# Other cyclic orders on PE, DVE and ACT in the local layers of a transformer kernel, and semaphore increments dropped

### What is the reference?

```python
for i in range(DEPTH):     # 6
    x = attn_layer(shift_tokens(x), Wqkv[i], q_scale[i], k_scale[i], Wo[i]) + x
    x = ffn_layer(shift_tokens(x), ln_g[i], ln_b[i], W1[i], b1[i], W2[i], b2[i]) + x

def attn_layer(x, Wqkv, qs, ksc, Wo):
    qkv = x @ Wqkv
    q, k, v = jnp.split(qkv, 3, -1)          # 16 heads of 64
    q = l2norm(q) * qs
    k = l2norm(k) * ksc
    q = q * cos * scale + rotate_half(q) * sin * scale
    k = k * cos * inv + rotate_half(k) * sin * inv
    out = local_attention(q, k, v)           # windows of 32, each sees itself and the one before
    return out @ Wo

def ffn_layer(x, g, bln, W1, b1, W2, b2):
    xn = layernorm(x) * g + bln
    a, gate = jnp.split(xn @ W1 + b1, 2, -1) # 341 each
    return a * jax.nn.gelu(gate, approximate=False) @ W2 + b2
```

### What does the change do?

The lists of PE, DVE and ACT in the local layers are put in other orders, and begin at another point of the round; PE's reaches one half further back. RING and BEHIND follow PE's list. The jobs, their number and what they compute stay, and POOL's and the DMA queue's orders too. The five increments and their semaphores go: two a round before scores, four before weighings, three before the gates, one each before the aggregation and the affine step.

```diff
@@ -969,14 +969,14 @@
         BANKS = 3
 
 
-        RING = [("project", 1, 5), ("project", 0, 0), ("xn",), ("qk", 0, 0), ("p", 3), ("gates_0_1",),
-                ("project", 0, 4), ("gate_2_value_0",), ("project", 0, 5), ("values_1_2",), ("qk", 0, 1),
-                ("project", 0, 1), ("project", 0, 2), ("project", 0, 3), ("qk", 0, 2), ("second_layer",), ("o", 2),
-                ("p", 0), ("project", 1, 0), ("qk", 0, 3), ("qk", 1, 0), ("project", 1, 1), ("o", 3), ("p", 1),
-                ("qk", 1, 1), ("project", 1, 2), ("project", 1, 3), ("project_out",), ("o", 0), ("qk", 1, 2),
-                ("qk", 1, 3), ("project", 1, 4), ("mid",), ("o", 1), ("p", 2)]
-        BEHIND = [2, 0, 4, 1, 3, 4, 2, 4, 2, 4, 1, 0, 0, 0, 1, 4, 3, 2, 0, 1, 1, 0, 3, 2, 1, 0, 0, 3, 2, 1, 1, 1, 3,
-                  2, 2]
+        RING = [("qk", 0, 2), ("second_layer",), ("p", 0), ("o", 3), ("qk", 0, 3), ("project", 1, 0), ("qk", 1, 0),
+                ("project", 1, 1), ("qk", 1, 1), ("project", 1, 2), ("p", 1), ("project", 1, 3), ("project_out",),
+                ("qk", 1, 2), ("p", 2), ("o", 0), ("qk", 1, 3), ("p", 3), ("mid",), ("project", 1, 4),
+                ("project", 0, 4), ("xn",), ("o", 1), ("project", 0, 0), ("gates_0_1",), ("project", 1, 5),
+                ("gate_2_value_0",), ("qk", 0, 0), ("project", 0, 1), ("project", 0, 5), ("project", 0, 2),
+                ("values_1_2",), ("project", 0, 3), ("o", 2), ("qk", 0, 1)]
+        BEHIND = [2, 5, 3, 4, 2, 1, 2, 1, 2, 1, 3, 1, 4, 2, 3, 3, 2, 3, 4, 2, 2, 4, 3, 0, 4, 2, 4, 1, 0, 2, 0, 4, 0,
+                  3, 1]
 
         def ring(*product):
             return ps[:, PB_R + RING.index(product) % BANKS, :]
@@ -1042,8 +1042,6 @@
                              "xn_ready", "xn_turned", "ln_ready"))
         gates_made, gate_2_made, values_made, gated, hid_ready, y_made = (
             sem(n) for n in ("gates_made", "gate_2_made", "values_made", "gated", "hid_ready", "y_made"))
-        gate_begins, score_begins, weigh_begins, aggr_begins, affine_begins = (
-            sem(n) for n in ("gate_begins", "score_begins", "weigh_begins", "aggr_begins", "affine_begins"))
         scores_open, f_turned, f_done, stored = sem("scores_open"), sem("f_turned"), sem("f_done"), sem("stored")
         OUT = ((0, 8, 0), (8, 6, 2), (14, 2, 0))
         N_WO, N_FFN = 8, 1 + 2
@@ -1357,7 +1355,6 @@
                 last.then_inc(stats_done, 1)
                 dve.wait_ge(stats_done, 3 * h + 1)
                 later(dve, ln_root, 3 * h)
-                dve.sem_inc(aggr_begins, 1)
                 for t in range(2):
                     last = dve.bn_aggr(ln_mv[:, t, :], ln_stats[:, t, :])
                 last.then_inc(stats_done, 1)
@@ -1419,39 +1416,39 @@
 
             def work(halves):
                 run = at_half(halves)
-                run(4, take_o, 3)
-                run(1, inverse_norms, 0)
-                run(1, scale, 0, 0)
-                run(1, scale, 0, 1)
-                run(1, norms, 1, 0)
-                run(3, shift, 2)
-                run(1, norms, 1, 1)
-                run(3, shift, 3)
-                run(1, norms, 1, 2)
                 run(1, norms, 1, 3)
                 run(3, take_o, 0)
                 run(1, norms_ready, 1)
                 run(4, add_attention)
+                run(1, inverse_norms, 1)
                 run(3, take_o, 1)
-                run(1, inverse_norms, 1)
                 run(4, statistics)
+                run(4, normalise)
+                run(2, take_v, 0, 4)
                 run(1, scale, 1, 0)
-                run(4, normalise)
+                run(1, scale, 1, 1)
+                run(3, take_o, 2)
+                run(0, norms, 0, 0)
+                run(4, hidden, 0)
                 run(2, shift, 0)
-                run(1, scale, 1, 1)
-                run(2, shift, 1)
-                run(2, take_v, 0, 4)
-                run(3, take_o, 2)
-                run(4, hidden, 0)
                 run(2, take_v, 0, 5)
+                run(0, norms, 0, 1)
                 run(4, hidden, 1)
                 run(4, hidden, 2)
-                run(0, norms, 0, 0)
-                run(0, norms, 0, 1)
                 run(0, norms, 0, 2)
+                run(2, shift, 1)
                 run(0, norms, 0, 3)
                 run(0, norms_ready, 0)
+                run(3, take_o, 3)
                 run(4, add_ffn)
+                run(0, inverse_norms, 0)
+                run(0, scale, 0, 0)
+                run(2, shift, 2)
+                run(0, norms, 1, 0)
+                run(0, norms, 1, 1)
+                run(0, scale, 0, 1)
+                run(0, norms, 1, 2)
+                run(2, shift, 3)
 
             all_halves(dve, 5, work)
 
@@ -1549,7 +1546,6 @@
                 h = half(l, b, u)
                 act.wait_ge(xn_turned, h + 1)
                 later(act, values_made, h)
-                act.sem_inc(affine_begins, 1)
                 act.activation(xc[:, :], ring("xn")[:, 0:HALF], ACT.Identity, bias=lnb[:, ds(l, 1)],
                                scale=lng_neg[:, ds(l, 1)]).then_inc(ln_ready, 1)
 
@@ -1560,7 +1556,6 @@
                 h = half(l, b, u)
                 act.wait_ge(*((gates_made, h + 1) if c < 2 else (gate_2_made, h + 1)))
                 later(act, hid_ready, 3 * (h - 1) + c + 1)
-                act.sem_inc(gate_begins, 1)
                 act.activation(gate[0:FF_ROWS[c], c, :], gate_ps(c), ACT.Gelu,
                                bias=b1[0:FF_ROWS[c], ds(l, 1), 3 + c]).then_inc(gated, 1)
 
@@ -1569,57 +1564,57 @@
 
             def work(halves):
                 run = at_half(halves)
-                run(3, exps, 0)
-                run(2, take_qk, 0, 1)
-                run(1, square, 0, 1)
                 run(1, take_raw, 0, 1)
+                run(3, mask_scores, 2)
                 run(1, square, 0, 2)
                 run(1, take_raw, 0, 2)
+                run(3, exps, 0)
                 run(1, square, 0, 3)
+                run(4, take_oT, 2)
+                run(2, take_qk, 0, 1)
                 run(1, take_raw, 0, 3)
+                run(3, mask_scores, 3)
                 run(2, take_qk, 0, 2)
                 run(3, exps, 1)
-                run(4, take_oT, 2)
+                run(3, take_p, 0)
                 run(1, norm_roots, 0)
-                run(3, take_p, 0)
+                run(4, take_oT, 3)
+                run(2, take_qk, 0, 3)
                 run(1, square, 1, 0)
                 run(1, take_raw, 1, 0)
-                run(2, take_qk, 0, 3)
                 run(2, take_qk, 1, 0)
                 run(1, square, 1, 1)
                 run(1, take_raw, 1, 1)
-                run(4, take_oT, 3)
+                run(2, take_qk, 1, 1)
+                run(1, square, 1, 2)
+                run(1, take_raw, 1, 2)
                 run(3, take_p, 1)
-                run(2, take_qk, 1, 1)
-                run(3, exps, 2)
-                run(1, square, 1, 2)
                 run(1, square, 1, 3)
                 run(2, mask_scores, 0)
+                run(1, take_raw, 1, 3)
+                run(3, exps, 2)
                 run(3, exps, 3)
-                run(1, take_raw, 1, 2)
-                run(1, take_raw, 1, 3)
                 run(1, norm_roots, 1)
+                run(2, take_qk, 1, 2)
+                run(3, take_p, 2)
                 run(3, take_oT, 0)
+                run(2, take_qk, 1, 3)
+                run(3, take_p, 3)
                 run(2, mask_scores, 1)
-                run(2, take_qk, 1, 2)
-                run(2, take_qk, 1, 3)
+                run(4, variance_root)
                 run(2, take_v, 1, 4)
+                run(4, use_gelu)
+                run(4, take_normalised)
                 run(3, take_oT, 1)
-                run(4, variance_root)
-                run(3, take_p, 2)
-                run(4, use_gelu)
-                run(2, take_v, 1, 5)
                 run(0, square, 0, 0)
                 run(0, take_raw, 0, 0)
-                run(4, take_normalised)
-                run(1, take_qk, 0, 0)
-                run(3, take_p, 3)
-                run(2, mask_scores, 2)
                 run(4, gates, 0)
                 run(4, gates, 1)
-                run(2, mask_scores, 3)
+                run(2, take_v, 1, 5)
                 run(4, gates, 2)
+                run(1, take_qk, 0, 0)
                 run(4, use_exp)
+                run(0, square, 0, 1)
 
             act.preload_act_table_set("natural_log_exp_and_others")
             all_halves(act, 5, work)
@@ -1666,7 +1661,6 @@
                         if u == 1:
                             pe.wait_ge(k_before, B * l + b + 1)
                     pe.wait_ge(masked, q + 2)
-                    pe.sem_inc(score_begins, 1)
                 for j in range(2 * part, 2 * part + 2):
                     for xy in range(2):
                         c = (2 * j + xy) * 64
@@ -1701,7 +1695,6 @@
                     pe.wait_ge(v_moved[u], moved(l, b, u))
```

(79 more changed lines are left out.)

### Where does the old version spend its time?

How to read it: one execution, slowest core, us unless ns; L and a number is a source line. 1 busy time by engine, 2 the same in 40 slices (tenths; PEclk the granted TensorE clock), 3 DMA queues, 4 the chain that set the end, 5 groups by cost and what they waited for, 6 DMA issues and landing times. The chain is left out here.

```text
span 1905.4 us, 78082 instructions
## 1 busy us (share of the span) xinstructions
PE 1794.2 (94%) x31832; PEld 1267.3 (67%) x31832; DVE 1403.8 (74%) x3018; ACT 1529.1 (80%) x3083; POOL 1526.5 (80%) x795
## 2 busy tenths in 40 slices
PE   7998548999999999999999999999999999999996
PEld 4666424676767767677766767676766767666765
DVE  3698545777777777777777777778777777777764
ACT  4467546888888888888888888889888888888873
POOL 2488779888988888888888888889887888888840
PEclk8999579999999999999999999999999999999998
DMA  2600000101012010113011030101021010210101
GB/s 90 193 1 1 1 22 22 45 25 45 22 43 82 25 43 25 45 30 92 25 27 40 26 100 23 44 25 43 25 80 45 23 45 25 58 31 25 45 25 44
DMA packets 50212, 79.90 MB, mean 42 GB/s; under 512 B 13212, under 2 KB 35534, under 8 KB 49102
## 3 DMA queue, kind: packets, MB, share of 16 engines
q1 hardware_dynamic: 49181, 73.95, 14.1%
q10 hardware_dynamic: 528, 1.05, 0.2%
q0 software_dynamic: 160, 0.00, 0.0%
HBM read 23.48 MB, written 3.57 MB: 14 GB/s over the span
## 5 line engine op out<-in xcount | busy, mean ns | idle before, releaser
L1221 POOL TENSOR_TENSOR rot<-raw,tab 128x1024 f32<-128x1024 f32 x192 | 453.1, 2360 | 191.5 <-DVE raw L1302 136.2
L1639 PE MATMUL ps_l<-wqkv,xT 128*128 128x512 f32 x1152 | 576.3, 603 | 8.9 <-ACT raw L1474 4.3
L1223 POOL TENSOR_TENSOR raw<-raw,tab 128x1024 f32<-128x1024 f32 x192 | 453.8, 2364 | 15.1
L1273 DVE TENSOR_REDUCE ps_l<-sq 128x8 f32<-128x512 f32 x384 | 263.2, 691 | 112.6 <-ACT sq L1468 111.9
L1468 ACT ACTIVATE sq<-ps_l 128x512 f32<-128x512 f32 x384 | 230.6, 601 | 48.3 <-PE ps_l L1639 44.4
L1656 PE MATMUL ps_l<-ident,rot 128*128 128x128 f32 x1536 | 240.0, 280 | 20.0 <-POOL rot L1229 15.8
L1639 PEld LDWEIGHTS ps_l<-wqkv,xT 128*128 128x128 f32 x1152 | 191.0, 192 | 98.8 <-issue 47.2
L1656 PEld LDWEIGHTS ps_l<-ident,rot 128*128 128x128 f32 x1536 | 177.9, 142 | 94.8 <-issue 58.8
L1474 ACT ACTIVATE raw<-ps_l 128x512 f32<-128x512 f32 x384 | 225.6, 601 | 15.5 <-POOL rot L1229 15.5
L1302 DVE TENSOR_TENSOR raw<-raw,ps_l 128x1024 f32<-128x1024 f32 x192 | 229.6, 1217 | 5.4
L1228 POOL TENSOR_TENSOR rot<-rot,raw 128x1024 f32<-128x1024 f32 x96 | 226.7, 2362 | 7.5
(11 more groups left out here) (218 smaller groups left out, 3451.7 us busy)
## 6 DMA issues: line engine op xcount, KB each, us to landing
vs<-v_l SPq DMA_DIRECT2D x48, 390.0 KB, 4.0
vs<-v_l SPq DMA_DIRECT2D x120, 130.0 KB, 3.3
vs<-v_l SPq DMA_DIRECT2D x48, 260.0 KB, 4.1
wqkv<-in_wqkv SPq DMA_DIRECT2D x6, 1536.0 KB, 7.8
lwo<-in_lwo SPq DMA_DIRECT2D x48, 64.0 KB
vw_flat<-vw_rows SPq DMA_DIRECT2D x4, 616.0 KB
vw<-vw_flat SPq DMA_DIRECT2D x4, 576.0 KB, 4.9
lw<-in_w SPq DMA_DIRECT2D x6, 341.0 KB
```

The source lines that it names most:

```text
L1221: pool.tensor_tensor(w, r, tab[:, u, 2 * k, t:t + 1, :].broadcast_to([P, HEADS, DH]), ALU.mult).then_inc(rot_step, 1)
L1223: pool.tensor_tensor(r, r, tab[:, u, 2 * k + 1, t:t + 1, :].broadcast_to([P, HEADS, DH]), ALU.mult).then_inc(rot_step, 1)
L1273: dve.tensor_reduce(n2[:, t, 8 * j:8 * j + 8], sq[:, i % NSQ, :].rearrange("p (h d) -> p h d", d=DH), X_AXIS, ALU.add).then_inc(n2_done, 1)
L1639: pe.matmul(ring("project", t, j), xT[:, b, c0:c0 + P], w, start=True, stop=True).then_inc(proj_made if j < 4 else values_projected[t], 1)
```

### How long did it take before?

| | |
|---|---|
| time, median of 3 runs | 1908.2 us (1905.19 to 1910.45) |
| the profiled execution: its own time | 1907.27 us |
| its span in the trace | 1905.4 us |
| mean granted clock of TensorE | 0.973 |
| PE busy | 1794.2 us (94%) |
| ACT busy | 1529.1 us (80%) |
| POOL busy | 1526.5 us (80%) |
| DVE busy | 1403.8 us (74%) |
| PE weight loads (PEld) busy | 1267.3 us (67%) |

### What was predicted before the run?

PE was taken to set the local layers' round, repeated 48 times. Gained stalls of 22 us and 3 us for six fewer PE increments made 1908 - 25 = 1883 us, range 1848 to 1924.

### What happened to the run time?

Change in run time: -0.19%.

The kernel after the change takes 1904.5 us (median of 20 runs, 1902.47 to 1908.55), beside 1908.5 us before (20 runs): ratio 0.9981, 95% interval 0.9973 to 0.9990. That is 4 us of the 25 that were forecast, inside the stated range, but a change of under 0.3%, to which the forecast had given a chance of only 0.14. The profiled execution took 1904.87 us, its span is 1903.1 us.

A forecast was written before the change was run, and what follows sets the result against it.

The forecast's parts named there:

- That PE sets the round: Local layers: PE is busy 494.8 of 500 us and sets the 33 us round; ACT and POOL need about 29 us.
- That the stalls ahead of scores are a lack of instructions: Ahead of scores (L1676): two score groups a round stall soon after another dense group, read as instructions coming too slowly.
- the size of the stalls: Score groups in the local layers: about 1.0 to 1.6 us a round, 50 to 75 us over 48 rounds.
- the usual 0.17 us: Wait before every dense group, even without an increment: about 176 of the 199 waits ahead of scores, 30 us.
- 1.22 and 0.76 us: Stalls of two score groups in the round, one in its middle (1.22), one ahead of it (0.76).
- the 46 that were called real stalls: Idle time ahead of scores: of 75.5 us, 30 are waits before every dense group, so 46 us are real stalls.
- That a third to a half of the stalls is gained: Score stalls under the new order: 0.4 to 0.5 us a round gained, 22 us.
- The group that was moved away from its neighbour: The score that stalled by 0.76 us, put some 5 us behind its neighbour by the new order.
- the other side: Second weighing waits for DVE and the dense cluster stalls: 0.4 us a round more than saved, 1927 us; slower 0.24.
- the new cluster of weighing, weighing and scores: Two weighings and a score, spread before, come within about 5 us of one another and may stall there.
- That the increments are worth 3 us: Six increments fewer on PE a round: 0.01 us taken, at most 0.17 us each, 3 us in all.

### Why was the prediction wrong in size?

The main cause of the small result: what the orders could win was small, and about 70% of what they won went to new fixed waits. TensorE (PE) has a full queue. 32.69 us of a round of 33.16 were jobs following one another at distances that are the same in each round. Only 0.468 us a round, 22 us in all, were stalls in the supply of PE's instructions; the new orders cut them to 0.251 us (10.4 us saved) and added 0.157 us a round of fixed waits (7.5 us lost). Measured were 4 us, 1908.5 to 1904.5, and with the orders alone, increments kept, the same (ratio 0.9976, interval 0.9967 to 0.9984; stalls 0.215 us a round, fixed part 32.903 us). These are 36 rounds of a trace each; all 42 whole rounds give 11.6 us saved and 7.6 lost, 65% in place of 70.

Point by point:

- That PE sets the round, and ACT, POOL and DVE have slack, was right. With four more transpositions a round, 0.44 us, the kernel took 17.6 us more, 0.37 us a round. At single places their results are still only just in time, as the losses below show.
- That the stalls ahead of scores are a lack of instructions, was right and is shown. The 22 longest of them all ended 2.3 to 2.8 us after a 16 KB packet of PE's program had begun to move. With the two halves of each score call joined to 128 matmuls in a row PE's idle time ahead of scores doubled, from 16.6 to 35.3 us (the kernel took 3.35% more, but a large part of that is waits at other places, which came with the new places of two score groups). It was incomplete: the DMA transfers of the shifted values, which fill the DMA engines just ahead of one score group (DMA share 1.02 from 1001 to 1003 us), are needed for most of the stalls. With those transfers cut to a sixteenth, orders unchanged, the kernel, which then lacks the shifted values of 15 of 16 heads, took 0.94% less and the stalls fell from 0.468 to 0.084 us a round.
- The step that failed first is the size of the stalls, taken as 1.0 to 1.6 us a round, 50 to 75 us; it measured 0.468 us a round, 22 us. It was read from the idle time of the weight loads (75.5 us) with only the usual 0.17 us taken off for each group, and from two waits of a single round, 1.22 and 0.76 us. The 0.76 us is no stall: behind a projection the first weight load of a dense group begins only 0.07 us before the projection's matmuls end, so the wait is as long as those matmuls. It came in every round and costs 0.093 us there (0.954 against 0.861 us from a projection to the next job). Above the usual 0.17 us it makes 26 us in 44 rounds of the 46 that were called real stalls; the 20 us that are left are 0.45 us a round. After the change three groups have it in each round instead of one, and the kernel is not slower for it. The 1.22 us was a real stall, but in that score group it came in about 12 of 36 rounds, 0.347 us a round on average.
- That a third to a half of the stalls is gained was right as a share (0.217 of 0.468 us, 46%; with the orders alone 54%). The group that was moved away from its neighbour gave 0.093 us of it and the group behind the transfers 0.156, and some 0.04 came back in groups that had not stalled before. A share of a term that was two to three times too large gave 22 us in place of 10.
- The step that was left out of the sum: what the new orders make worse. It stood only under the other side (1927 us, which lies above the stated range), as a wait for DVE at the second weighing and a stall in the new cluster of weighing, weighing and scores. Neither came to much: the third weighing stalls by 0.02 us a round and ("score", 0, 0) by 0.02. The loss came at other places, the largest at the transposition of xmid and the job ahead of it, together 0.10 us a round above the usual. With the transfers cut short, so that hardly a stall is left in either, the old orders took 0.9906 of the kernel before and the new ones 0.9932; the intervals overlap a little, but the fixed part of the round is 0.149 us longer in the trace with the new ones.
- That the increments are worth 3 us was near the mark for the change, for no good reason. With the old orders they have no price at their place: the fixed part of the round is the same without them, and with PE's six done twice the ratio is 0.9992 (0.9982 to 1.0002). Yet without them and with the old orders the kernel took 0.42% less, 8 us, and without PE's six alone 0.35% less; with the new orders leaving them out saved nothing: it took 0.056 us a round off the fixed part, at one projection in every second round, and the stalls rose by 0.036. What they change with the old orders is how often a score group runs dry (14 waits instead of 23 over 44 rounds). A reason that fits is that another number of instructions a round shifts which jobs the borders between the 16 KB pieces of PE's program fall on; this was not tried by itself and stays open.

A small wait in a full queue isn't easily won back either: with the new orders and the transposition of xmid moved behind the next weighing, to save 0.10 us a round, the kernel took 0.92% more than the kernel before. The transposition of xn then waited for DVE, and the distance ahead of it grew from 0.788 to 1.273 us.

### What carries over to other kernels?

On a PE with a full queue, don't count idle time of the weight loads as loss (here it rose ahead of scores from 75.5 to 89.2 us while the time fell by 4 us): take the distance from one job's first matmul to the next's over many rounds, and split it in medians (fixed) and the rest (stalls). Here only the second fell with the dense groups put elsewhere (from 0.468 to 0.251 us a round, while the first rose by 0.157), so a new order has to be priced at every seam (the border of two jobs) that it moves, most of all where another engine's result was just in time. Where an irregular stall stands behind a DMA burst, try the burst before the order: here cutting it brought four to five times what the reordering did (0.94% against 0.19%). That kernel left out values that are needed, so this is the size of what lies there and not yet a way to get it.

### What did the runs show of the hardware?

- PE's program came in packets of 16 KB, and behind the bursts of data they came later: the next one began 4.09 us behind a burst's first packet and, with the transfers cut short, 3.28 us (medians of 44 and 45 rounds). In the kernels before and after two of them never began less than 3.4 us apart, in no run less than 3.2, and the stalled score groups went on mostly 2.3 to 2.8 us after one began. A run of 64 weight loads and matmuls takes 0.79 us, from its start to that of the next job. Between 400 and 1800 us 22 such runs of the kernel before and 14 of the one after stalled by over 0.2 us; each began 1.4 to 2.3 us behind the end of another, and 15 and 12 of them were ("score", 1, 0), behind the burst too; with two runs of 128 a round there were 43 waits ahead of scores, where there had been 23 over the same 1,450 us.
- Entering a dense group of 64x32 tiles from 128x128 ones costs PE 0.093 us (from four transpositions to the next job 0.530 us, and 0.437 between 128x128 jobs), leaving it 0.055 us towards a transposition (four of them take 0.492 us then, and 0.437 otherwise) and 0.10 us towards a projection (0.962 and 0.861 us), by the medians of the trace before.
- The drain behind the last rounds isn't the same from kernel to kernel. Without the increments, TensorE's granted clock fell to 0.5 of full speed for parts of the last 47 us, in which PE was idle in between; in the kernel before it did so only in the last 13. At the first projection of the last half the profiled execution was 6.7 us ahead (1780.4 against 1787.1 us), and at its end 0.1 us (1905.3 against 1905.4). How much of this the clock makes was not tried. The stretch from 1850 to 1890 us, before and without the increments (clock is the third number from the end):

```profile
1850.00:1890.00 40.00, 32.27 (x663) 24.81 (x662) 20.50 (x50) 18.40 (x33) 0.00 (x0) 1.00 0.11 29
```

```profile
1850.00:1890.00 40.00, 31.49 (x514) 24.65 (x514) 14.93 (x39) 12.27 (x23) 0.00 (x0) 0.83 0.11 28
```
